# The opening of a two-layer transformer kernel, dealt anew on all engines

## The chip, the cores and the metric

One NeuronCore of a Trainium2 chip runs the whole kernel. The metric is the device time of one execution in microseconds (us). The kernel before took 1875.94 us, the median of three runs (1875.61 to 1876.31).

## The reference

The input is x, 32 sequences of 256 tokens by 256 channels, and one condition vector of 256 per sequence. Two layers follow each other, all in fp32:

```python
# layer 0
h = silu(c @ t_w1 + t_b1); scale, shift = split(h @ t_w2 + t_b2)      # one such net per norm
nx = rmsnorm(x) * w_norm1 * (1 + scale) + shift
q, k, v = nx @ wq + bq, nx @ wk + bk, nx @ wv + bv                     # 16 heads of 16
q, k = rope(q), rope(k)                                               # t*cos + rotate_half(t)*sin
x = x + softmax(q k^T / 4) v @ wo + bo
nx = ada_rmsnorm(x, second net)
x = x + (gelu(nx @ w_gate) * (nx @ w_up)) @ w_down                     # 1024 hidden
# layer 1
h = gamma(c) * layernorm(x) + beta(c);  attention without rope;  out = attn @ Wp + bp + x
x = gamma(c) * layernorm(out) + beta(c) + out
```

## The kernel before, in words

A job is one sequence in one layer: jobs 0 to 31 are layer 0, 32 to 63 layer 1. Each matmul of a projection is done as three in a rounded fp32 type: the operand a is split into a high part (a rounded copy, by ScalarE) and a low part (a minus high, by VectorE), and `exact` adds high*high, low*high and high*low (L288 to L290). So every weight that is used this way must first be loaded into a staging tile, rounded by ScalarE (`high_weights`, wh, L1165) and subtracted by VectorE (`low_weights`, wl, L884). Weight 0 is the attention's, 1, 2 and 3 are w_gate, w_up and w_down of the FFN, each 128 x 2048. There are two staging tiles: weights 0 and 2 share one, 1 and 3 the other. They lie in the memory that later holds hid_h and hid_l, the halves of the FFN's hidden values.

All engines run lists written out by hand; only semaphores order them against each other. PE, VectorE, ScalarE, GpSimd and SP (which issues most DMAs) each have their own list. The work is pipelined in steps. Step i has 8 slots (two heads each). In slot sl PE makes `scores(i, sl)` into s_pair (L342), VectorE takes the row maxima (`maxima`, L725); PE makes the transposed scores of job i-1 (`scores_t`, L363) into t_pair, with the maxima subtracted through an extra row, ScalarE takes the exponentials (`exps`, L1179), and PE multiplies by V (`pv`, L374). s_pair and t_pair are single: the next scores wait for the maxima, the next transposed scores for the exponentials. In job 0 alone, odd slots of scores use t_pair.

The way of q and k of a job, for each half t: PE `project_qk` into a bank of d_banks; ScalarE `qk_bias` (L1224); SP `swap`, four DMAs that exchange channel groups into qk_sw (L1615); VectorE `times_cos` (L843) and GpSimd `rope_sum`, a product with the sines (L1513) and a sum (L1517); ScalarE `qk_higher` (L1230); VectorE `qk_lower` (L848); then six DMAs of 128 KB into stack, three for the lower partitions by SP (`build_stack`, L1629) and three for the upper. For jobs 0 to 2 the upper three are issued by ScalarE (`build_stack_upper`, L1161), later all six by SP. `max_turn` on PE, `take_m` on ScalarE and `max_rows` on SP (L1635) bring the maxima into the stack's extra row.

A norm goes `sumsA`, `moments` (VectorE), `rootA` (GpSimd), `scaleA` (VectorE), `turnA` (PE transposes), `affineA`, `norm_highA` (ScalarE), `norm_lowA` (VectorE).

Steps 0, 1 and 2 have lists of their own; from step 3 (`SHARED`) `long_step` is the loop, and from step 35 `short_step`. The FFN of job i-3 runs within step i, so its weights are first used in step 3: PE waits for all three ahead of the loop. In step 0 PE has project_v(1) and bias_row(1) (a bias through the projection) ahead of scores(0, 0). ScalarE rounds weight 1 ahead of job 0's stack, weight 2 between step 0 and its first exponential, weight 3 in slot 6 of step 1. SP issues the loads of weights 2 and 3 with these lines:

```python
            sp.wait_ge(split_l[0], 2)
            sp.wait_ge(row_made, 1)
            sp.dma_start(stage[2], w_all[2]).then_inc(staged[2], 16)
            ...
            sp.wait_ge(split_l[1], 1)
            sp.dma_start(stage[3], w_all[3]).then_inc(staged[3], 16)
```

## Time and profile before

| what | us |
|---|---|
| median of three runs | 1875.94 |
| the profiled execution | 1874.61 |
| its span in the profile | 1872.8 |
| PE busy | 1788.7 (96%) |
| VectorE busy | 1387.8 (74%) |
| ScalarE busy | 1323.1 (71%) |
| GpSimd busy | 447.7 (24%) |

The profile is of one execution. A row of a timeline gives the start, the busy time, the engine, the line of the kernel, the operation, output and input tiles, shapes, the count of merged instructions, and in brackets how long the engine had been idle and which instruction released it. A busy time ends when the result is written, so the next matmul can start before it. PEclk is the granted clock of TensorE as a share of the full one. In a window the DMA share is the mean busy share of 16 engines; overlapping packets can bring it over 1. SPq and ACTq are DMA issues, not transfers.

### The profile page before, as it was taken

The page shows a single profiled execution, that of the slowest core. Times are in us where ns is not written, and L with a number is a line of the kernel's source. Part 1 is how long each engine was busy: PE and PEld are TensorE (multiplying, and loading weights), DVE is VectorE, ACT ScalarE, POOL GpSimd, SP SyncE. Part 2 cuts the span into 40 slices and gives each one's busy share as a digit, 9 for nine tenths or more (in the row PEclk, how much of TensorE's full clock was granted, in tenths as well). Part 3 has the DMA queues.
Part 4 walks back from the last instruction along what each step waited for, and adds up shares of the span by engine and source line. Part 5 has one row for each costly group of instructions (what it writes and reads, how often), then busy time and mean ns, then how long its engine had stood idle before and what let it go on. Part 6 is the DMA issues. An engine that isn't in the chain of part 4 may idle for free.

```text
span 1872.8 us, 45198 instructions
## 1 busy us (share of the span) xinstructions
PE 1788.7 (96%) x17232; PEld 1462.6 (78%) x17232; DVE 1387.8 (74%) x2452; ACT 1323.1 (71%) x2128; POOL 447.7 (24%) x390
## 2 busy tenths in 40 slices
PE   7689999999999999999999998999999999999996
PEld 6458888888888888888888887888777777777773
DVE  5667777777777777777777775566888888888885
ACT  3457777767776777777677765667787878788775
POOL 2303323222323223232323232000211111111113
PEclk8689999999999999999999999999999999999999
DMA  6734454545445454544444454344677777777773
GB/s 172 150 61 84 88 91 81 86 86 96 83 85 95 83 91 87 91 81 86 94 90 84 86 93 92 58 86 78 141 144 149 140 153 136 154 139 147 140 140 80
DMA packets 149831, 196.58 MB, mean 105 GB/s; under 512 B 21554, under 2 KB 90450, under 8 KB 149235
## 3 DMA queue, kind: packets, MB, share of 16 engines
q1 hardware_dynamic: 147410, 191.34, 53.2%
q10 hardware_dynamic: 2208, 2.36, 0.9%
q8 instruction: 140, 2.29, 0.6%
q14 instruction: 73, 0.59, 0.2%
HBM read 49.86 MB, written 25.23 MB: 40 GB/s over the span
## 4 chain that ended last, share of the span: by engine, by line
PE 41%; issue 33%; DMA 10%; SPq 6%; POOL 5%; ACT 3%; DVE 2%; ACTq 0%; POOLq 0%; DVEq 0%
PE d_banks L288 10%; PE d_banks L289 8%; PE d_banks L290 8%; DMA stack<-qk_hl 8%; SPq L1629 5%; PE o_bank L374 5%; PE s_pair L342 4%; PE d_banks L294 3%; PE t_pair L363 2%; DVE mx L725 1%; POOL rstdb L1491 1%; ACT qk_hl L1230 1%; POOL gated L1524 1%; POOL qk_sw L1524 1%; DMA qk_sw<-qk 1%
## 5 line engine op out<-in xcount | busy, mean ns | idle before, releaser
L725 DVE TENSOR_REDUCE mx<-s_pair 128x4 f32<-128x1024 f32 x508 | 620.8, 1222 | 213.8 <-PE s_pair L342 209.2
L1179 ACT ACTIVATE probs<-t_pair 128x1024 f32<-128x1024 f32 x508 | 520.8, 1025 | 252.1 <-PE t_pair L363 246.8
L288 PE MATMUL d_banks<-nbh,wh 128*128 128x256 f32 x1024 | 300.0, 293 | 0.8 <-DVE qk_hl L857 0.7
L289 PE MATMUL d_banks<-nbh,wl 128*128 128x256 f32 x1024 | 288.8, 282 | 0.0
L290 PE MATMUL d_banks<-nbl,wh 128*128 128x256 f32 x1024 | 287.7, 281 | 0.0
L342 PE MATMUL s_pair<-stack 48*128 48x256 f32 x2032 | 258.5, 333 | 26.5 <-DVE mx L725 13.2
L374 PE MATMUL o_bank<-probs,val 128*17 128x256 f32 x4096 | 274.7, 386 | 2.7 <-ACT probs L1179 2.7
L342 PEld LDWEIGHTS s_pair<-stack 48*128 48x128 f32 x2032 | 153.4, 187 | 107.5 <-issue 25.3
L288 PEld LDWEIGHTS d_banks<-nbh,wh 128*128 128x128 f32 x1024 | 193.7, 189 | 33.5 <-issue 29.1
L363 PE MATMUL t_pair<-stack 49*128 49x256 f32 x2032 | 205.0, 280 | 10.4 <-ACT probs L1179 10.2
L289 PEld LDWEIGHTS d_banks<-nbh,wl 128*128 128x128 f32 x1024 | 193.8, 189 | 0.0
L290 PEld LDWEIGHTS d_banks<-nbl,wh 128*128 128x128 f32 x1024 | 193.6, 189 | 0.0
L1513 POOL TENSOR_TENSOR qk_sw<-qk_sw,rope 128x512 f32<-128x512 f32 x64 | 112.4, 1756 | 283.5 <-DMA qk_sw<-qk 283.5
L363 PEld LDWEIGHTS t_pair<-stack 49*128 49x128 f32 x2032 | 159.0, 189 | 12.4 <-ACT probs L1179 9.7
L374 PEld LDWEIGHTS o_bank<-probs,val 128*17 128x17 f32 x4096 | 94.6, 97 | 88.9 <-ACT probs L1179 3.3
L288 PE MATMUL d_banks<-nah,wh 128*128 128x256 f32 x512 | 158.7, 310 | 3.4 <-ACT gated L1258 1.7
L288 PE MATMUL d_banks<-wh,hid_h 128*128 128x256 f32 x512 | 148.2, 289 | 0.0
L290 PE MATMUL d_banks<-nal,wh 128*128 128x256 f32 x512 | 146.6, 286 | 0.0
L289 PE MATMUL d_banks<-nah,wl 128*128 128x256 f32 x512 | 146.3, 286 | 0.0
L289 PE MATMUL d_banks<-wh,hid_l 128*128 128x256 f32 x512 | 144.5, 282 | 0.0
L290 PE MATMUL d_banks<-wl,hid_h 128*128 128x256 f32 x512 | 144.3, 282 | 0.0
L1491 POOL TENSOR_TENSOR rstdb<-msb,mhalf 128x2 f32<-128x2 f32 x64 | 44.9, 702 | 338.0 <-DVE msb L760 189.3
(137 smaller groups left out, 3756.7 us busy)
## 6 DMA issues: line engine op xcount, KB each, us to landing
stack<-qk_hl SPq DMA_DIRECT2D x750, 128.0 KB, 4.7
qk_sw<-qk SPq DMA_DIRECT2D x256, 64.0 KB, 2.0
x_in<-in_x SPq DMA_DIRECT2D x32, 256.0 KB, 3.2
x_res<-in_x SPq DMA_DIRECT2D x32, 256.0 KB, 2.6
mid<-x_rowed SPq DMA_DIRECT2D x32, 256.0 KB, 4.9
mid_n<-x_nrm SPq DMA_DIRECT2D x32, 256.0 KB, 3.2
x_in<-mid_n SPq DMA_DIRECT2D x32, 256.0 KB, 6.2
x_res<-mid SPq DMA_DIRECT2D x32, 256.0 KB, 5.5
```

Of the source, the lines that this page charges most:

```text
L288: mm(o, ah, bh, start=start and k == 0, stop=False, skip_group_check=True)
L289: mm(o, al, bh, start=False, stop=False, skip_group_check=True)
L290: last = mm(o, ah, bl, start=False, stop=stop and k == len(pairs) - 1, skip_group_check=True)
L294: return mm(o, a, ident[:, :], start=True, stop=True, is_transpose=True)
L342: last = mm(banks[par][:, q * S:(q + 1) * S], stack[p0:p0 + ROWS, r, sl, 0, q * P:(q + 1) * P], stack[p0:p0 + ROWS, r, sl, 1, :], start=Tr ...
L363: last = mm(banks[par][:, k * S:(k + 1) * S], stack[p0:p0 + ROWS + 1, r, sl, 1, k * P:(k + 1) * P], stack[p0:p0 + ROWS + 1, r, sl, 0, :], ...
L374: last = mm(o_bank[32 * h:32 * h + HD + 1, 0:S], val[:, j % VALS, k, 4 * g + h, :], probs[:, g % 2, k, h, :], start=k == 0, stop=k == TT - ...
L725: V.tensor_reduce(mx[:, half, :, s::HALF].rearrange("p q c -> p c q"), pair[:, :, :].rearrange("p c (q k) -> p c q k", q=TT), AX_X, ALU.ma ...
L1179: A(probs[:, g % 2, :, h:h + 2, :].rearrange("p k j q -> p j k q"), pair[:, :, :].rearrange("p c (k q) -> p c k q", k=TT), ACT.Exp, scale= ...
L1491: G.tensor_tensor(rstd[1][:, :], ms[1][:, :], mhalf[:, :], ALU.pow).then_inc(n.rstdB, 1)
L1513: G.tensor_tensor(qk_sw[:, t, :, :], qk_sw[:, t, :, :], rope[:, 1:2, :].broadcast_to([P, 2, S]), ALU.mult).then_inc(n.sins, 1)
L1629: sp.dma_start(*stack_piece(j, t, par, piece)).then_inc(n.stack1 if t else n.stack0, 16)
```

## The change

- PE: scores(0, 0) moves behind job 1's q and k projections, ahead of project_v(1); scores(0, 1) and (0, 2) ahead of bias_row(1). Job 0's scores and job 2's projections alternate in a new order. Steps 1 and 2 get lists of their own (`second_step`, `third_step`): turnA(3) goes from step 0 to slot 0 of step 1, project_qk(3, .) to slots 3 and 5. The wait for the weights ahead of the loop is replaced by `weights_ready` at the first use of each.
- VectorE: `rope_first` does all of the rope of job 0's first half, which GpSimd shared; the maxima of job 0 go first in each place, other work behind them. Weight 1's lower part is done in two halves in slots 1 and 5 of step 1, those of weights 2 and 3 in slots 0 to 3 of step 3 (`low_half`), no longer in steps 1 and 2.
- ScalarE: weights are rounded in halves (`high_half`): weight 1 before qk_higher(0, 0) and before qk_higher(1, 0), weight 2 in slots 3 and 6 of step 2, weight 3 in slots 1 and 2 of step 3. affineA(3) and norm_highA(3) move into step 1. The upper stack pieces of (1, 1) and (2, 1) are no longer its own (`UPPER_BY_ACT`); those of (2, 0) move from slot 3 to slot 4 of step 1.
- GpSimd: rope_sum(0, 0) is gone; add_row(0) moves ahead of rope_sum(3, 1).
- SP: the load of weight 2 moves ahead of build_stack(1, 0), that of weight 3 from ahead of swap(3, 0) to ahead of build_stack(3, 0); load_res(0) and load_x(4) move behind build_stack(2, 1) and max_rows(1, 1); max_rows(0, 1) moves ahead of swap(2, 1), and swap(3, 0), swap(3, 1) both stand behind max_rows(1, 0).

The diff, with single lines of context:

```diff
--- before
+++ after
@@ line 36 of before
 SHARED = 3
+UPPER_BY_ACT = ((0, 0), (0, 1), (1, 0), (2, 0))
 LAST_ITERATION = JOBS + 3
@@ line 456 of before
+def weights_ready(c, j, p):
+    if j == 0 and p == 0:
+        pe.wait_ge(split_h[c], 2)
+        pe.wait_ge(split_l[c], 2)
 def gate(j, p):
     wait(pe, n.lowB, j, 1, 1)
+    weights_ready(1, j, p)
     ffn_in(j, take_bank(j, f"G{p}", n.gelued, 4 * j + p + 1), p, wh[1], wl[1], n.gate_made)
     wait(pe, n.lowB, j, 1, 1)
+    weights_ready(2, j, p)
     ffn_in(j, take_bank(j, f"U{p}", n.multed, 4 * j + p + 1), p, wh[2], wl[2], n.up_made)
     wait(pe, n.h_low, j, 4, 2 * part + 2)
+    weights_ready(3, j, tt + part)
     if part == 0:
@@ line 540 of before
-def early_step(i):
+def second_step():
     for sl in range(SLOTS):
-        attend(i, sl)
-        weigh(i, sl)
+        attend(1, sl)
+        weigh(1, sl)
         if sl == 0:
-            max_turn(i - 1, 1)
+            max_turn(0, 1)
+            turnA(3)
+        if sl == 3:
+            project_qk(3, 0)
+        if sl == 4:
+            max_turn(1, 0)
+        if sl == 5:
+            project_qk(3, 1)
+def third_step():
+    for sl in range(SLOTS):
+        attend(2, sl)
+        weigh(2, sl)
+        if sl == 0:
+            max_turn(1, 1)
         if sl == 1:
-            if on(i - 2):
-                o_turn(i - 2)
-            if i == 1:
-                project_qk(i + 2, 0)
+            o_turn(0)
         if sl == 3:
-            if on(i - 2):
-                turn_attn(i - 2)
-            if i == 1:
-                project_qk(i + 2, 1)
+            turn_attn(0)
         if sl == 4:
-            max_turn(i, 0)
-            if on(i - 2):
-                project_out(i - 2)
-        if sl == 7 and on(i - 2):
-            turnB(i - 2)
-            turnA(i + 2)
+            max_turn(2, 0)
+            project_out(0)
+        if sl == 7:
+            turnB(0)
+            turnA(4)
@@ line 625 of before
 project_qk(1, 1)
+scores(0, 0)
 project_v(1)
+pe.wait_ge(mods1, 2)
+scores(0, 1)
+scores(0, 2)
 pe.wait_ge(w1_in[3], 16)
 bias_row(1, [w1_out[:, k, :] for k in range(KT)])
-pe.wait_ge(mods1, 2)
-for sl in range(SLOTS):
-    scores(0, sl)
-    if sl == 1:
-        pe.wait_ge(row_taken, 2)
-        for k in range(4):
-            last = turn(o_bank[0:B, k * P:(k + 1) * P], mod[:, 4 + k // 2, k % 2, :])
-        last.then_inc(gs_turned, 1)
-    if sl == 3:
-        max_turn(0, 0)
-    if sl == 4:
-        project_qk(2, 0)
-    if sl == 6:
-        project_qk(2, 1)
-    if sl == 7:
-        project_v(2)
-        turnA(3)
+scores(0, 3)
+pe.wait_ge(row_taken, 2)
+for k in range(4):
+    last = turn(o_bank[0:B, k * P:(k + 1) * P], mod[:, 4 + k // 2, k % 2, :])
+last.then_inc(gs_turned, 1)
+scores(0, 4)
+max_turn(0, 0)
+project_qk(2, 0)
+scores(0, 5)
+project_qk(2, 1)
+scores(0, 6)
+project_v(2)
+scores(0, 7)
 pe.wait_ge(ones_in, 16 * 2 * STACKS)
 pe.wait_ge(gs_copied, 1)
-for i in range(1, SHARED):
-    early_step(i)
-for c in range(1, 4):
-    pe.wait_ge(split_h[c], 1)
-    pe.wait_ge(split_l[c], 1)
+second_step()
+third_step()
 for i in range(SHARED, SHORT):
@@ line 878 of before
-def low_weights(c):
-    dve.wait_ge(staged[c], 16)
-    dve.wait_ge(split_h[c], 1)
-    V.tensor_tensor(wl[c][:, :], stage[c], wh[c][:, :].bitcast(F32), ALU.subtract).then_inc(split_l[c], 1)
+def low_half(c, half):
+    part = slice(half * WCOLS // 2, (half + 1) * WCOLS // 2)
+    dve.wait_ge(split_h[c], half + 1)
+    V.tensor_tensor(wl[c][:, part], stage[c][:, part], wh[c][:, part].bitcast(F32), ALU.subtract).then_inc(split_l[c], 1)
+def rope_first():
+    dve.wait_ge(n.swapped0, 64)
+    times_cos(0, 0)
+    link(V.tensor_tensor(qk_sw[:, 0, :, :], qk_sw[:, 0, :, :], rope[:, 1:2, :].broadcast_to([P, 2, S]), ALU.mult))
+    dve.wait_ge(n.coss, 1)
+    V.tensor_tensor(qk[:, 0, :, :], qk[:, 0, :, :], qk_sw[:, 0, :, :], ALU.add).then_inc(n.roped, 1)
@@ line 894 of before
             times_cos(2, 0)
+        if sl == 1:
+            low_half(1, 0)
+        if sl == 2:
             norm_lowA(3)
-        if sl == 1:
+        if sl == 3:
             qk_lower(2, 0)
-        if sl == 2:
+        if sl == 4:
             times_cos(2, 1)
-        if sl == 3:
+        if sl == 5:
+            low_half(1, 1)
+        if sl == 6:
             qk_lower(2, 1)
-        if sl == 4:
-            low_weights(2)
-        if sl == 5:
-            times_cos(3, 0)
-        if sl == 6:
-            qk_lower(3, 0)
-        if sl == 7:
-            times_cos(3, 1)
     for sl in range(SLOTS):
-        if sl == 6:
-            moments(0, 1, n.msB, True)
+        maxima(2, sl)
+        if sl == 0:
+            times_cos(3, 0)
+        if sl == 1:
+            norm_o(0)
         if sl == 2:
-            norm_o(0)
-        maxima(2, sl)
-        if sl == 1:
+            qk_lower(3, 0)
+        if sl == 3:
+            times_cos(3, 1)
+            attn_low(0)
+        if sl == 4:
             sumsA(4)
             moments(4, 0, n.msA, True)
-        if sl == 2:
-            qk_lower(3, 1)
-        if sl == 3:
-            attn_low(0)
-            scaleA(4)
-        if sl == 4:
             dve.wait_ge(gs_stored, 16)
             sumsB(0)
-            low_weights(3)
+            qk_lower(3, 1)
         if sl == 6:
+            moments(0, 1, n.msB, True)
+            scaleA(4)
+        if sl == 7:
             scaleB(0)
@@ line 953 of before
                 low_w1(2)
+        if i == SHARED and sl < 4:
+            low_half(2 + sl // 2, sl % 2)
         if sl == 1:
@@ line 1094 of before
 dve.wait_ge(rope_in, 16)
-times_cos(0, 0)
+rope_first()
 norm_lowA(1)
 qk_lower(0, 1)
+maxima(0, 0)
 net_mods(1)
-dve.wait_ge(staged[1], 16)
-dve.wait_ge(split_h[1], 1)
-V.tensor_tensor(wl[1][:, :], stage[1], wh[1][:, :].bitcast(F32), ALU.subtract).then_inc(split_l[1], 1)
+maxima(0, 1)
+maxima(0, 2)
+times_cos(1, 0)
 take_row(1)
-for sl in range(SLOTS):
-    maxima(0, sl)
-    if sl == 0:
-        times_cos(1, 0)
-    if sl == 1:
-        qk_lower(1, 0)
-        dve.wait_ge(gs_turned, 1)
-        V.tensor_copy(gs_part[0:B, :, :],
-                      o_bank[0:B, :].rearrange("b (t n) -> b t n", t=TT)).then_inc(gs_copied, 1)
-    if sl == 2:
-        norm_lowA(2)
-    if sl == 3:
-        times_cos(1, 1)
-    if sl == 4:
-        sumsA(3)
-        moments(3, 0, n.msA, True)
-    if sl == 5:
-        qk_lower(1, 1)
-    if sl == 6:
-        scaleA(3)
+maxima(0, 3)
+norm_lowA(2)
+maxima(0, 4)
+qk_lower(1, 0)
+maxima(0, 5)
+dve.wait_ge(gs_turned, 1)
+V.tensor_copy(gs_part[0:B, :, :], o_bank[0:B, :].rearrange("b (t n) -> b t n", t=TT)).then_inc(gs_copied, 1)
+times_cos(1, 1)
+maxima(0, 6)
+sumsA(3)
+moments(3, 0, n.msA, True)
+qk_lower(1, 1)
+maxima(0, 7)
+scaleA(3)
 second_step()
@@ line 1160 of before
-def high_weights(c):
+def high_half(c, half):
+    part = slice(half * WCOLS // 2, (half + 1) * WCOLS // 2)
     act.wait_ge(staged[c], 16)
-    A(wh[c][:, :], stage[c], ACT.Copy).then_inc(split_h[c], 1)
+    A(wh[c][:, part], stage[c][:, part], ACT.Copy).then_inc(split_h[c], 1)
@@ line 1260 of before
     wait(act, n.down_made, j - 1, 2, 2)
+    if j == 0 and p == 0:
+        act.wait_ge(split_l[2], 2)
     A(hid_h[:, 2 * p:2 * p + 2, :], gate_of(p), ACT.Copy).then_inc(n.h_high, 1)
@@ line 1284 of before
             take_m(0, 1)
+            affineA(3)
+        if sl == 1:
+            norm_highA(3)
+        if sl == 2:
             qk_higher(2, 0)
-        if sl == 1:
-            qk_bias(3, 0)
-        if sl == 2:
-            qk_higher(2, 1)
-        if sl == 3:
-            build_stack_upper(2, 0)
-            qk_bias(3, 1)
         if sl == 4:
             take_m(1, 0)
+            qk_bias(3, 0)
+            build_stack_upper(2, 0)
         if sl == 5:
-            qk_higher(3, 0)
+            qk_higher(2, 1)
         if sl == 6:
-            high_weights(3)
+            qk_bias(3, 1)
@@ line 1307 of before
             take_m(1, 1)
-            build_stack_upper(2, 1)
         if sl == 2:
-            qk_higher(3, 1)
+            qk_higher(3, 0)
         if sl == 3:
+            high_half(2, 0)
             attn_high(0)
             take_m(2, 0)
+        if sl == 5:
+            qk_higher(3, 1)
+        if sl == 6:
+            high_half(2, 1)
         if sl == 7:
@@ line 1346 of before
                 high_w1(1)
+        if i == SHARED and sl in (1, 2):
+            high_half(3, sl - 1)
         if sl == 2 and on(i - 3, 0):
@@ line 1437 of before
 norm_highA(1)
-high_weights(1)
+high_half(1, 0)
 qk_higher(0, 0)
@@ line 1447 of before
 norm_highA(2)
+high_half(1, 1)
 qk_higher(1, 0)
+take_m(0, 0)
 build_stack_upper(1, 0)
-take_m(0, 0)
 qk_bias(2, 0)
 qk_higher(1, 1)
-build_stack_upper(1, 1)
+take_v(2)
 qk_bias(2, 1)
-take_v(2)
-affineA(3)
-norm_highA(3)
-high_weights(2)
 act.wait_ge(mods1, 2)
@@ line 1512 of before
                     ALU.mult).then_inc(n.sins, 1)
-    wait(pool, n.sins, j, 2, t + 1)
+    wait(pool, n.sins, j, 2, t)
     wait(pool, n.coss, j, 2, t + 1)
@@ line 1558 of before
 pool.wait_ge(rope_in, 16)
-for j in range(2):
-    rope_sum(j, 0)
-    rope_sum(j, 1)
+rope_sum(0, 1)
+rope_sum(1, 0)
+rope_sum(1, 1)
 rootA(3)
-for j in range(2, 4):
-    rope_sum(j, 0)
-    rope_sum(j, 1)
+rope_sum(2, 0)
+rope_sum(2, 1)
+rope_sum(3, 0)
 pool.wait_ge(row_taken, 2)
 add_row(0)
+rope_sum(3, 1)
 rootA(4)
@@ line 1625 of before
             wait(sp, n.qk_low, j, 4, 2 * t + 2)
-        for par in (0,) if j < SHARED else (0, 1):
+        for par in (0,) if (j, t) in UPPER_BY_ACT else (0, 1):
             sp.dma_start(*stack_piece(j, t, par, piece)).then_inc(n.stack1 if t else n.stack0, 16)
@@ line 1737 of before
 load_x(3)
+sp.wait_ge(split_l[0], 2)
+sp.wait_ge(row_made, 1)
+sp.dma_start(stage[2], w_all[2]).then_inc(staged[2], 16)
 build_stack(1, 0)
 swap(2, 0)
-sp.wait_ge(split_l[0], 2)
-sp.wait_ge(row_made, 1)
-sp.dma_start(stage[2], w_all[2]).then_inc(staged[2], 16)
 build_stack(1, 1)
+max_rows(0, 1)
 swap(2, 1)
 sp.dma_start(gs_rows, gs_part[0:B, :, :].rearrange("b t n -> b (t n)")).then_inc(gs_stored, 16)
-max_rows(0, 1)
-sp.wait_ge(split_l[1], 1)
-sp.dma_start(stage[3], w_all[3]).then_inc(staged[3], 16)
+build_stack(2, 0)
+max_rows(1, 0)
+swap(3, 0)
+swap(3, 1)
+build_stack(2, 1)
+max_rows(1, 1)
 sp.wait_ge(mods1, 2)
 sp.wait_ge(mods, 1)
-swap(3, 0)
-build_stack(2, 0)
-max_rows(1, 0)
-swap(3, 1)
 load_res(0)
 load_x(4)
-build_stack(2, 1)
-max_rows(1, 1)
-load_res(1)
+sp.wait_ge(split_l[1], 2)
+sp.dma_start(stage[3], w_all[3]).then_inc(staged[3], 16)
 build_stack(3, 0)
 max_rows(2, 0)
+load_res(1)
 for i in range(SHARED, SHORT):
```

## Rows read from the trace of the kernel before

**Rows 1.** Windows by step: length, busy PE, PEld, DVE, ACT, POOL, clock, DMA share, GB/s.
```profile
42.46:63.31 20.85, 11.77 (x79) 9.49 (x79) 15.29 (x23) 2.84 (x7) 6.61 (x5) 0.67 0.76 114
63.31:89.88 26.57, 16.33 (x139) 10.99 (x139) 17.04 (x17) 16.44 (x26) 8.58 (x7) 0.74 0.81 166
89.88:118.99 29.11, 19.98 (x162) 12.44 (x162) 20.00 (x31) 13.99 (x20) 6.12 (x6) 0.73 0.42 79
118.99:153.30 34.31, 33.88 (x307) 28.03 (x307) 22.47 (x40) 25.25 (x39) 5.52 (x5) 0.93 0.42 71
153.30:189.87 36.57, 36.16 (x342) 31.11 (x342) 26.89 (x51) 25.58 (x40) 10.77 (x10) 1.00 0.44 81
```

**Rows 2.** Timeline of PE: start us, us, what [idle before, its releaser].
```profile
37.79 0.36 PE L288 MATMUL d_banks<-wh,nah 128*128 128x256 f32 x1 [1.75 <-ACT qk L1224]
...
42.46 0.51 PE L342 MATMUL s_pair<-stack 48*128 48x256 f32 x4
...
71.22 0.80 PE L363 MATMUL t_pair<-stack 49*128 49x256 f32 x4 [5.32 <-ACT probs L1179]
...
94.72 0.79 PE L342 MATMUL s_pair<-stack 48*128 48x256 f32 x4
...
114.39 0.79 PE L342 MATMUL s_pair<-stack 48*128 48x256 f32 x4 [2.81 <-DVE mx L725]
...
118.99 0.79 PE L342 MATMUL s_pair<-stack 48*128 48x256 f32 x4
```

**Rows 3.** Timeline of ScalarE; ACTq is its queue of DMA issues.
```profile
57.88 0.84 ACT L1224 ACTIVATE qk<-d_banks,vec 128x256 f32<-128x256 f32 x2 [3.38 <-PE d_banks L290]
...
68.34 1.91 ACT L1165 ACTIVATE wh<-stage 128x2048 fp32r<-128x2048 f32 x1 [2.73 <-DMA stage<-in_w_all]
...
70.16 1.00 ACT L1179 ACTIVATE probs<-t_pair 128x1024 f32<-128x1024 f32 x1
...
78.99 0.57 ACTq L1161 DMA_DIRECT2D stack<-qk_hl  x1
...
94.89 1.89 ACTq L1161 DMA_DIRECT2D stack<-qk_hl  x3
```

**Rows 4.** Timeline of VectorE in the opening.
```profile
28.30 1.75 DVE L795 TENSOR_TENSOR nal<-nfA,nah 128x512 fp32r<-128x512 f32 x1
...
38.97 2.29 DVE L1106 TENSOR_TENSOR wl<-stage,wh 128x2048 fp32r<-128x2048 f32 x1
...
43.01 1.23 DVE L725 TENSOR_REDUCE mx<-s_pair 128x4 f32<-128x1024 f32 x1
...
49.61 0.69 DVE L848 TENSOR_TENSOR qk_hl<-qk,qk_hl 128x512 fp32r<-128x512 f32 x1 [2.09 <-ACT qk_hl L1230]
```

**Rows 5.** Timeline of GpSimd, the first rope half.
```profile
27.73 1.77 POOL L1513 TENSOR_TENSOR qk_sw<-qk_sw,rope 128x512 f32<-128x512 f32 x1 [4.29 <-DMA qk_sw<-qk]
...
29.59 1.59 POOL L1517 TENSOR_TENSOR qk<-qk,qk_sw 128x512 f32<-128x512 f32 x1
```

**Rows 6.** Timeline of SP's DMA issues.
```profile
37.67 2.48 SPq L1615 DMA_DIRECT2D qk_sw<-qk  x4
...
61.33 0.55 SPq L1745 DMA_DIRECT2D stage<-in_w_all  x1
```

**Rows 7.** The saturated window, and DMAs in the chain in order of time.
```profile
34.00:49.00 15.00, 9.29 (x52) 7.11 (x51) 9.25 (x23) 4.23 (x10) 4.11 (x3) 0.73 1.07 142
...
39.55 6.11 DMA qk_sw<-qk
...
80.25 6.84 DMA stack<-qk_hl
...
96.13 4.07 DMA stack<-qk_hl
```

**Rows 8.** Timeline of PE: one matmul at each level of the clock.
```profile
55.23 0.41 PE L289 MATMUL d_banks<-nah,wl 128*128 128x256 f32 x1
...
59.17 0.28 PE L290 MATMUL d_banks<-nal,wh 128*128 128x256 f32 x1
```

## The prediction

> **What bounds the kernel now.** I read the busy time by stretch first, cut at the first scores of each step [rows 1]. In step 3 (118.99 to 153.30) PE is busy for 33.88 of 34.31 us, in step 4 for 36.16 of 36.57: from there on TensorE sets the pace, and a step is 36.6 us whatever came before it. The three stretches ahead are another thing: PE is busy 11.77 of 20.85, 16.33 of 26.57 and 19.98 of 29.11 us, at a mean granted clock of 0.67 to 0.74. Here no engine is full; a chain of short waits sets the time. Since the change rewrites only what stands before step 4, and PE's order after it is the same, the question is one number: when do the first scores of step 3 start, now at 118.99 [rows 2]. What they gain is kept to the end one for one, as nothing later waits for a fixed date.
>
> PE's own order of time [rows 2] gives the marks: job 0's first scores at 42.46, step 3 at 118.99, and between them the edges 63.31 and 89.88 at which rows 1 are cut. The largest single hole is in step 1: the second transposed scores (71.22) sat 5.32 us behind ScalarE's first exponential. ScalarE's list [rows 3] says why: ahead of it stands the rounding of the third weight (68.34, 1.91 us), which waited for a load that SP issued only at 61.33 [rows 6]; the exponential came at 70.16, 6.85 us after the step's first scores.
>
> **The change part by part.**
>
> *Job 0's first rope half goes to VectorE.* On GpSimd it took 1.77 and 1.59 us from 27.73 and ended at 31.18 [rows 5]. On VectorE it is three operations of the size that takes 0.69 us at 49.61 [rows 4], one with a wait on its own write (I put 0.1): 27.7 + 2.1 = 29.8. So ScalarE's rounding, VectorE's lower part and the stack's DMAs come 1.4 us earlier; GpSimd is also not in its second product when VectorE wants the lower part, which I count at 0.3. Sum 1.7. What it displaces is norm_lowA(1), which itself took 1.75 instead of 0.69 beside GpSimd and will end near 30.4 as it does now (28.30 + 1.75 is 30.05), so PE's projections behind it stay put.
>
> *First scores ahead of job 1's V.* PE sat idle for 1.75 us, from 36.04, until V(1) at 37.79 [rows 2]. The scores need the stack's first half: 6 pieces of 128 KB, at the 142 GB/s that the saturated stretch 34 to 49 shows [rows 7] 5.5 us. The DMAs start 1.7 us earlier, near 32.3, so the stack is there at about 38.3, not at 36: the scores come at 38.3 (now 42.46) and V(1) behind them waits until then, 0.8 us later than now. Nobody needs it soon: its readers are job 2's norm and V(2).
>
> *Step 0 to step 1.* The swap of job 1 was issued from 37.67 and its last DMA landed 6.11 us after 39.55 [rows 6, 7], which is the saturated queue and not its size; all of it moves 1.7 earlier, to 44.0. But now three maxima stand ahead. VectorE from 41.5 (the first maximum to 40.0, then net_mods, 1.4): slow scores 0.8, two maxima of 1.2 [rows 4], a wait of 0.6 for GpSimd's product, cosine 0.6, row 0.4, PE's fourth scores and its maximum 1.4, the norm 0.6, the next maximum 1.3: 49.6. So qk_lower(1,0) comes when it does now (49.61). The gain comes after it: three maxima (3.6), the copy (0.6), cosine (0.6), sums and moments (1.4), qk_lower (0.6) and 2.4 of waits for PE give 58.8. Now ScalarE holds qk_higher(1,1) behind the bias of job 2, which it could only do at 57.88 [rows 3], and everything behind it waits. **Step 1 starts at 58.8: 4.5 earlier** (bounds 2 and 6: the 1.7 alone with little more, or all waits for PE gone).
>
> *Step 1.* The third weight's rounding leaves ScalarE's list, so the 5.3 us hole closes: ScalarE is through with job 2's bias near 57. VectorE's 2.28 us for a whole lower half (2.29 at 38.97, [rows 4]) becomes two halves of 1.2 in other slots: nothing net. Turning and rounding job 3's norm comes in (PE waits about 1 us for take_m); ScalarE's last whole rounding (1.91) moves out, of which I count 1.8. 26.57 - 5.3 + 1.0 - 1.8 = 20.5, so **step 2 starts at 79.3**, 10.6 earlier. A floor under it: the upper pieces of job 2's stack stay on ScalarE's queue, now behind qk_bias(3,0), at 72; before they went at 78.99 [rows 3] and the last had landed at 87.09 [rows 7], 8.1 us later through a full queue. With less in it I take 5.5: 77.5, just covered by the maxima; with 8.1 it would be 80.1, 0.8 late. Bounds for step 1: 3 less (the hole closes but the stack is late) to 7.5 less.
>
> *Step 2.* Now 29.11. The hole before its second scores (89.88 to 94.72, [rows 2]) was ScalarE's rounding of the fourth weight ahead of two exponentials: 1.9 back. The whole lower half before the seventh maximum (PE waited 2.81, [rows 2]) is gone: 2.3 back. Upper pieces at 94.89 [rows 3] held stack 2's second half until 100.20 [rows 7]; SP now issues all six, from about 80: 0.8 back. Added: two half roundings on ScalarE (0.95 each, half of 1.91) and add_row before GpSimd's last rope sum, which waits for a load issued late: 1.4. 29.11 - 5.0 + 1.4 = 25.5; **step 3 starts at 104.8**. Bounds 1 and 6 less.
>
> *Step 3.* It receives four halves of 1.2 on VectorE and two of 0.95 on ScalarE. VectorE is busy 22.47 of 34.31 us, so 4.8 fits; ScalarE's two fall where PE hands over banks through it, and I count 1.0 on the path. Uncovered they would be 6.7. Against it: the step's mean granted clock is 0.93 [rows 1], which is 4.8 us at the lower of its two levels (1.2 of 2.4 GHz), where a matmul record is 0.41 us long instead of 0.28 [rows 8]; a denser opening could return up to 2. Bounds 2 less to 4 more.
>
> *SP's queue.* The third weight's load (1 MB) moves ahead of job 1's stack, at about 43.5, the fourth's from 72.5 to about 86, ahead of job 3's stack. The third took 7.0 us to land beside other pieces (61.33 to 68.34), which is the most that each can cost the queue; I take 3. Small-packet traffic from 32.3 to step 3 is 7 stack halves of 0.79 MB and 6 swaps of 0.26: 7.1 MB, at 142 GB/s 50 us; with 6 for weights and 4 for x, 60. The queue could be done at 92, with 7 for each load at 100, so it doesn't bind at 104.8, but has only 5 to 12 us of slack.
>
> *The port.* VectorE's norm_lowA beside GpSimd shows what a meeting costs: 1.75 against 0.69, and GpSimd's product 1.77 [rows 4, 5]. Six operations with two inputs come to stand at new places of VectorE's list before step 3 and are in my sums at their undisturbed time: three of the first rope, the two halves of the second weight, job 3's norm. One meeting in four (0.3 each) is 1.5 us, inside the sums above. The Trainium skill (SBUF — State Buffer, the section on its two physically separate sides) says that the port pair is an exclusive lock and the loser blocks for the whole instruction. If every one met a GpSimd operation (1.3 to 1.8) it would be 8 to 9 us; that is a rival below.
>
> **Sum.** 118.99 - 4.5 - 6.1 - 3.6 = 104.8, 14.2 earlier; 1.0 goes back in step 3: 13.2. The profiled execution took 1874.61 (span 1872.8 and 1.8 around it): 1861.4. The median shown, 1875.94, is 1.3 above: 1862.7, said as 1863.
>
> **The rivals.**
> - *The DMA queue becomes the bound.* For: it shows a share of 1.07 from 34 to 49. If the early weight load pushes the swap of job 2 and stack (2,0) back by 3, and the late one stack (3,0) by 3, the gain is 7: 1869. Against: the slack above.
> - *Port collisions on VectorE.* All six meetings at 1.3, less the 1.5 counted: 6 lost, gain 7: 1869. Against: GpSimd is busy 8.58 of 26.57 us in step 1 [rows 1].
> - *The first scores don't move.* If the stack lands only at 42, step 0 is as before and V(1) is 4 us late; gain 13.2 - 4.5 = 8.7: 1867. That would be a change that doesn't do what its first words say.
> - *More than counted.* The clock stays full between the denser matmuls, which gives back 0.13 us a matmul [rows 8] over some 20 on the path, and step 3 is 2 shorter: 4.6 to 5 more, 1858.
> - *Slower.* One mechanism: PE enters step 3 at the lower clock and stays there. Price: 0.41 instead of 0.28 us [rows 8], 0.13 a matmul, in a step with 307 of them [rows 1]. It decides past 102 matmuls (13.2 over 0.13), a third of the step, and gives 1877 at 112. Against: now the lower level lasts 4.8 us of the step, and PE has full work there.
>
> **How the numbers follow.** Forecast 0.60; DMA queue 0.10; port 0.07; first scores 0.06; more than counted 0.13; slower 0.03; 0.01 that all cancels. This kernel's runs tell 0.2% (3.8 us) from no change. The range takes the forecast's own spread (about 5 us, from the bounds of three steps that partly cancel) and reaches to the rivals at 1858 and 1869: 1857 to 1869. Faster 0.95, same 0.02, slower 0.03.
>
> **What would show it.** Right: no exponential released by a weight load; first scores near 38.3; steps 1, 2 and 3 at about 59, 79 and 105; step 4 then 35 us after step 3, and step 5 36.6 after that. Wrong: in steps 1 and 2 scores released by a stack DMA rather than by a maximum (the queue); VectorE's two-input operations at 1.3 or more (the port); step 3 longer than 37 us (the clock or the added halves). The whole forecast falls if step 3 starts after 112.

## The result and the profile after

The changed kernel ran in 1866.4 us (median of 7, 1863.2 to 1875.0), the kernel before in 1877.6 beside it (median of 7, 1875.6 to 1882.9). The ratio is 0.9942, with a 95% interval of 0.9922 to 0.9963: 11 us gained, with 7 to 15 possible. The forecast was 1863 with 1857 to 1869 around it and a gain of 13.2. The profiled execution took 1866.42 us, its span 1864.6.

The windows of the kernel after, cut at the first scores of each step and with the columns of [rows 1]:

```profile
40.05:60.02 19.97, 16.41 (x93) 13.21 (x93) 16.02 (x30) 5.75 (x11) 6.36 (x5) 0.74 0.99 184
60.02:80.35 20.33, 16.50 (x142) 11.37 (x143) 16.48 (x17) 13.22 (x22) 5.09 (x4) 0.75 0.52 96
80.35:107.18 26.83, 19.81 (x163) 12.10 (x163) 19.43 (x32) 14.80 (x22) 9.01 (x8) 0.71 0.73 138
107.18:141.96 34.78, 34.24 (x307) 28.21 (x306) 26.93 (x44) 26.85 (x41) 5.53 (x5) 0.93 0.42 70
141.96:178.37 36.41, 36.10 (x342) 31.12 (x343) 26.50 (x51) 25.55 (x40) 10.70 (x10) 1.00 0.43 81
```

Against [rows 1] the lengths are 19.97 for 20.85 (step 0), 20.33 for 26.57 (step 1), 26.83 for 29.11 (step 2), 34.78 for 34.31 (step 3) and 36.41 for 36.57 (step 4). With the first scores 2.41 earlier, step 3 starts 2.41 + 0.88 + 6.24 + 2.28 = 11.8 us earlier. PE's busy time in step 1 has hardly moved (16.33 and 16.50): what left are its waits.

PE's timeline of the kernel after, as in [rows 2]:

```profile
40.05 0.50 PE L343 MATMUL s_pair<-stack 48*128 48x256 f32 x4 [2.81 <-DMA stack<-qk_hl]
...
60.02 0.51 PE L343 MATMUL s_pair<-stack 48*128 48x256 f32 x4 [2.45 <-DVE mx L739]
...
80.35 0.50 PE L343 MATMUL s_pair<-stack 48*128 48x256 f32 x4 [1.18 <-DVE mx L739]
...
91.00 0.50 PE L343 MATMUL s_pair<-stack 48*128 48x256 f32 x4 [1.56 <-DMA stack<-qk_hl]
...
103.85 1.11 PE L295 MATMUL d_banks<-ident,xn 128*128 128x128 f32 x4 [2.26 <-DVE xn L792]
...
106.16 1.08 PE L295 MATMUL d_banks<-ident,x_in 128*128 128x128 f32 x4 [1.20 <-ACT nfB L1228]
...
107.18 0.79 PE L343 MATMUL s_pair<-stack 48*128 48x256 f32 x4
```

The wait of 5.32 us behind ScalarE's first exponential is gone, and so are the 2.81 ahead of the seventh scores. Steps 1 and 2 start behind a maximum of VectorE. Two waits of step 2 are new: a stack's DMA at 91.00, and the turning of job 0's norm at the step's end (103.85). The 1.20 at 106.16 behind it was there before too, at 117.98.

The opening's times below are those of the first maximum of each step on VectorE (L739 of the kernel after, L725 before), which come 0.5 to 1.5 us behind the scores. They say more than totals do: the identical code from step 4 to the last step took 1669.9 to 1682.2 us in the traces of this study, while from step 0's to step 3's mark the changed opening took 67.4, 67.5 and 69.6 in the three traces that have it unaltered (e6_halves_doubled, after, c_changed_again). The 2.1 us between these three are the yardstick for every difference below, as each experiment has one trace.

| kernel | step 0 mark | lengths of steps 0, 1, 2, 3 | steps 0 to 2 | step 3 mark | steps 4 to 63 | time |
|---|---|---|---|---|---|---|
| before | 43.0 | 20.9, 27.5, 28.5, 34.0 | 76.9 | 119.9 | 1672.8 | 1874.6 |
| after | 40.6 | 20.0, 20.3, 27.1, 34.5 | 67.5 | 108.1 | 1675.5 | 1866.4 |
| e1_round_moved | 41.5 | 22.1, 25.4, 29.9, 33.3 | 77.4 | 118.9 | 1670.6 | 1871.1 |
| e7_load_moved | 41.2 | 22.5, 24.4, 28.6, 34.4 | 75.5 | 116.6 | 1673.3 | 1872.3 |
| e8_load_and_round_moved | 43.4 | 20.8, 23.7, 30.1, 33.3 | 74.5 | 117.9 | 1673.9 | 1873.2 |
| e2_round_and_load_back | 40.3 | 18.7, 26.8, 27.1, 34.6 | 72.5 | 112.8 | 1674.0 | 1869.6 |
| e9_weight2_in_step1 | 41.0 | 18.5, 22.8, 26.7, 33.8 | 68.0 | 109.0 | 1678.1 | 1869.3 |
| e3_first_back | 40.1 | 19.6, 20.0, 26.3, 34.6 | 65.9 | 106.0 | 1676.2 | 1864.9 |
| e4_rope_back | 41.8 | 19.0, 19.9, 27.6, 33.8 | 66.5 | 108.4 | 1669.9 | 1860.2 |
| e5_upper_back | 39.5 | 19.9, 19.7, 27.5, 33.8 | 67.1 | 106.6 | 1670.2 | 1858.7 |
| e6_halves_doubled | 39.8 | 19.9, 19.8, 27.7, 36.7 | 67.4 | 107.3 | 1674.0 | 1866.2 |
| g12_turn_and_stack_first | 40.8 | 19.1, 19.8, 22.8, 34.5 | 61.6 | 102.5 | 1676.5 | 1862.0 |
| g3_all | 40.5 | 19.8, 19.7, 22.5, 34.6 | 61.9 | 102.4 | 1682.2 | 1867.5 |
| c_changed_again | 40.9 | 22.0, 20.4, 27.3, 34.6 | 69.6 | 110.5 | 1677.0 | 1870.1 |

The time in the last column is of the profiled execution alone. The kernel before took 1876.2 beside e1 to e4 and 1872.7 beside e5 to e8 (one run each), so differences of a few us in this column are chance.

### The profile page after: what moved, and what is told of

It is laid out like the page before. It is cut to its first block, busy times and chain, and to the rows that moved or that the text cites. A ratio compares the mean times of both kernels' runs of the same rounds, so it can differ in the third digit from the quotient of the medians.

```text
span 1864.6 us, 45201 instructions
## 1 busy us (share of the span) xinstructions
PE 1790.8 (96%) x17232; PEld 1464.7 (79%) x17232; DVE 1390.5 (75%) x2457; ACT 1324.0 (71%) x2131; POOL 443.6 (24%) x388
## 3 DMA queue, kind: packets, MB, share of 16 engines
q8 instruction: 140, 2.29, 0.6%
q10 hardware_dynamic: 1472, 1.57, 0.6%
## 4 chain that ended last, share of the span: by engine, by line
PE 43%; issue 32%; DMA 10%; SPq 6%; POOL 4%; DVE 2%; ACT 2%; POOLq 0%; ACTq 0%; DVEq 0%
PE d_banks L289 10%; DMA stack<-qk_hl 9%; PE d_banks L290 9%; PE d_banks L291 9%; SPq L1653 6%; PE o_bank L375 5%; PE s_pair L343 5%; PE d_banks L295 4%; PE t_pair L364 2%; DVE mx L739 1%; POOL rstdb L1514 1%; ACT qk_hl L1249 1%; POOL qk_sw L1547 1%; POOL gated L1547 1%; DMA x_in<-mid_n 0%
## 5 line engine op out<-in xcount | busy, mean ns | idle before, releaser
L739 DVE TENSOR_REDUCE mx<-s_pair 128x4 f32<-128x1024 f32 x508 | 621.4, 1223 | 216.7 <-PE s_pair L343 211.5
```

The lines of the kernel that those rows point to most:

```text
L739: V.tensor_reduce(mx[:, half, :, s::HALF].rearrange("p q c -> p c q"), pair[:, :, :].rearrange("p c (q k) -> p c q k", q=TT), AX_X, ALU.ma ...
```

## The experiments

### Step 1: whose are the 6 us?

**Only the rounding moved, in the kernel before (e1_round_moved).**

```diff
             norm_highA(3)
-            high_weights(2)
             act.wait_ge(mods1, 2)
...
                         build_stack_upper(2, 0)
+                        high_weights(2)
                         qk_bias(3, 1)
```

> The kernel before with one edit: ScalarE rounds weight 2 behind its fourth exponential of step 1 and no longer ahead of the first; load, lower part and everything else stay. Theory (the hole was real time): exponential 0 follows its scores at about 64.5, step 1 shrinks from 26.6 to about 21.3 us, step 3 starts near 113.7 instead of 118.99, the execution is 5 us shorter than before. Rival (the hole only covered another wait, the stack of job 2 or GpSimd's rope): step 1 stays above 25, step 3 starts after 117.5, gain under 1.5.

Steps 0 to 2 took 77.4 against 76.9 in the kernel before: nothing, as the rival had it. Step 1 alone was 2.0 shorter, and steps 0 and 2, where nothing was edited, 2.5 longer. The execution as a whole took 1871.1 beside 1876.2, which alone would have passed for the theory's 5 us; the marks don't show it. ScalarE's timeline in this kernel:

```profile
65.04 1.01 ACT L1179 ACTIVATE probs<-t_pair 128x1024 f32<-128x1024 f32 x1
...
75.79 0.63 ACT L1230 ACTIVATE qk_hl<-qk 128x512 fp32r<-128x512 f32 x1 [4.00 <-POOL qk L1517]
```

The exponential came at 65.04 instead of 70.16 [rows 3]: the hole is closed as the sum had it. Then ScalarE waited 4.00 us for the second half of job 2's rope. SP's queue and the chain of waits of the same kernel say why:

```profile
60.84 0.54 SPq L1745 DMA_DIRECT2D stage<-in_w_all  x1
61.43 2.30 SPq L1629 DMA_DIRECT2D stack<-qk_hl  x3
63.82 2.87 SPq L1615 DMA_DIRECT2D qk_sw<-qk  x4
...
66.10 6.46 DMA qk_sw<-qk
```

The swap of 4 times 64 KB is issued from 63.82 and its last transfer takes 6.46 us, behind the third weight's 1 MB and three pieces of the stack. The hole of 5.3 us had covered most of this. So in step 1 two chains stood beside each other, nearly equal: load, rounding, exponential; and load, swap, rope, stack.

**Only the load moved (e7_load_moved), and both (e8_load_and_round_moved), in the kernel before.**

```diff
+            sp.dma_start(stage[2], w_all[2]).then_inc(staged[2], 16)
             build_stack(1, 0)
             max_rows(0, 0)
             swap(2, 0)
-            sp.dma_start(stage[2], w_all[2]).then_inc(staged[2], 16)
```

The load's two waits go with it; e8 has the edit of e1 beside it.

> The kernel before with one edit: SP issues weight 2's load ahead of job 1's stack instead of behind the swap of job 2; its rounding stays ahead of the first exponential. Theory (load and rounding place are worth something only together with the swaps that the load delays): the first exponential comes near 67 (rounding no longer waits, but still 1.9 in front), the swaps of job 2 land 2 to 3 earlier, step 1 falls from 27.5 to about 23, step 3 starts 3 to 5 earlier. Rival (the place of the load changes only the first exponential): step 1 near 24.5 but step 2 gives it back, under 2 in all.

> The kernel before with both edits: load early, and rounding behind the fourth exponential. Theory (together they free the hole and the swap): step 1 about 21, from first scores to step 3 about 70 to 71 instead of 76.9. Rival (SP's own list, which puts job 3's swap ahead of job 2's stack, is what holds step 1): above 75.

The load alone gave 1.4 us over steps 0 to 2, which is inside the spread, and both gave 2.4, which is hardly outside it; step 1 went from 27.5 to 24.4 and 23.7, and 1.7 and 1.4 of that were not there over the three steps. In the whole neither was faster than the kernel before beside it (1872.3 and 1873.2 for 1872.7). The theory had 70 to 71 for both and is wrong, and 74.5 doesn't reach its rival's 75 either. The swap of job 2's second half shows how little the load's place does for the queue. SP's and GpSimd's timelines of e7:

```profile
63.07 2.47 SPq L1615 DMA_DIRECT2D qk_sw<-qk  x4
...
70.33 1.27 POOL L1513 TENSOR_TENSOR qk_sw<-qk_sw,rope 128x512 f32<-128x512 f32 x1 [2.64 <-DMA qk_sw<-qk]
```

From the first issue to GpSimd's product, which the swap releases, it is 7.3 us here and 7.2 in e8, where it was 8.8 in e1 and in the kernel before. VectorE's timeline of e8 shows what else was left in step 1:

```profile
75.85 1.22 DVE L725 TENSOR_REDUCE mx<-s_pair 128x4 f32<-128x1024 f32 x1
78.53 2.29 DVE L884 TENSOR_TENSOR wl<-stage,wh 128x2048 fp32r<-128x2048 f32 x1 [1.47 <-ACT wh L1165]
80.74 1.22 DVE L725 TENSOR_REDUCE mx<-s_pair 128x4 f32<-128x1024 f32 x1
```

The maximum at 75.85 is followed by the next only at 80.74: the whole lower half waits 1.47 us for ScalarE's whole rounding and then takes 2.29.

**Both put back, in the changed kernel (e2_round_and_load_back).**

```diff
             qk_bias(2, 1)
+            high_half(2, 0)
+            high_half(2, 1)
             act.wait_ge(mods1, 2)
...
-                    if sl == 3:
-                        high_half(2, 0)
...
-                    if sl == 6:
-                        high_half(2, 1)
...
-            sp.dma_start(stage[2], w_all[2]).then_inc(staged[2], 16)
             build_stack(1, 0)
             max_rows(0, 0)
             swap(2, 0)
+            sp.dma_start(stage[2], w_all[2]).then_inc(staged[2], 16)
```

> The changed kernel with weight 2 as before: its load behind the swap of job 2 and both its roundings ahead of the first exponential. Theory: the load lands near 65, the first exponential comes near 67 instead of 60.9, step 2 starts near 86 instead of 80.35, step 3 near 113 instead of 107.2. Rival (rounding early costs only its own 2.0 us, the load isn't late): step 3 near 109.

Step 1 went from 20.3 to 26.8, steps 0 to 2 from 67.5 to 72.5, and step 3's mark from 108.1 to 112.8, as the theory had it. ScalarE's timeline of this kernel shows the old hole again, larger:

```profile
63.83 2.00 ACT L1184 ACTIVATE wh<-stage 128x1024 fp32r<-128x1024 f32 x2 [6.26 <-DMA stage<-in_w_all]
65.73 1.00 ACT L1198 ACTIVATE probs<-t_pair 128x1024 f32<-128x1024 f32 x1
```

**The early load kept, weight 2's halves in step 1 (e9_weight2_in_step1).** First ScalarE's list of step 1, then VectorE's; the same calls go from ScalarE's step 2 and VectorE's step 3.

```diff
+                    if sl == 3:
+                        high_half(2, 0)
+                        high_half(2, 1)
...
                     if sl == 4:
+                        low_half(2, 0)
+                        low_half(2, 1)
                         times_cos(2, 1)
```

> The changed kernel with weight 2's four half roundings in step 1 (both of ScalarE in slot 3, both of VectorE in slot 4) instead of steps 2 and 3; weight 3 stays in step 3. Theory (where VectorE's 2.4 us stand matters: they lie between maxima of a step whose scores wait for each maximum): step 1 grows from 20.1 (mean of four traces) by 3 to 4, steps 2 and 3 together fall by 1 or less, so step 4 starts 2 to 3 later than 142. Rival (only the load and the swaps mattered): step 1 within 1 of 20.1.

Step 1 took 22.8, 2.5 more than in the changed kernel and 4 less than in e2. Steps 2 and 3, relieved of these halves, were 0.4 and 0.7 shorter, steps 0 to 2 together came to 68.0, inside the spread of the changed opening, and step 4's mark to 142.8 for 142.6. The theory had it 2 to 3 later: the halves lengthen step 1, but nothing of that is seen behind it. What follows from the five: no single edit carries step 1's 6 us. Load and rounding in their old places cost the changed kernel 6.5 in step 1 and 5.0 over steps 0 to 2 (e2; 2.9 against its second trace), while mending both in the kernel before gives 3.8 and 2.4 (e8). The rest hangs on the other edits, which weren't tried one by one. The order of SP's swaps and stacks, which was e8's rival, stays open.

### The first scores and job 0's rope

**Job 1's V and the bias row ahead of the first scores again (e3_first_back).**

```diff
-            scores(0, 0)
             project_v(1)
-            pe.wait_ge(mods1, 2)
-            scores(0, 1)
-            scores(0, 2)
...
             bias_row(1, [w1_out[:, k, :] for k in range(KT)])
+            pe.wait_ge(mods1, 2)
+            scores(0, 0)
+            scores(0, 1)
+            scores(0, 2)
             scores(0, 3)
```

(and on VectorE net_mods and take_row ahead of the maxima.)

> The changed kernel with the first scores where they were: PE makes V(1) and the bias row ahead of scores 0 to 3 of job 0, VectorE its modulations and the row copy ahead of the maxima. Theory (my sum: the early scores carry the gain of step 0): first scores near 43, step 1 starts near 62.5 instead of 60.0, step 3 near 109.5. Rival (PE's projections of job 2 and the rope of job 1 set step 1, not the scores): first scores near 43 but step 1 within 0.7 of 60.0 and step 3 within 1 of 107.2.

Nothing was lost. PE's timeline of this kernel:

```profile
37.83 1.02 PE L320 MATMUL o_bank<-x_nrm,oT 128*128 128x256 f32 x4
38.78 0.69 PE L321 MATMUL o_bank<-oT,gated 1*128 1x256 f32 x2
39.57 0.50 PE L343 MATMUL s_pair<-stack 48*128 48x256 f32 x4
```

V and the bias row fit whole into the time in which the changed kernel's PE waits for the stack, and the scores came at 39.57, not later than its 40.05. The theory, first scores near 43, is wrong: here the order is worth nothing.

It isn't always so. In twelve of the fourteen traces the first scores come 5.5 to 5.8 us after ScalarE has issued the last upper piece of the stack, in either order; in the kernel before and in e8 it is 7.2 and 7.1. Windows from V(1) to the first scores, of the kernel before and of e1, whose code is the same up to there:

```profile
37.79:42.46 4.67, 4.67 (x18) 3.60 (x18) 3.40 (x9) 1.84 (x4) 0.00 (x0) 0.63 1.06 139
```

```profile
37.74:40.84 3.10, 3.10 (x19) 2.38 (x20) 3.03 (x9) 0.95 (x3) 0.00 (x0) 1.00 1.01 134
```

In the kernel before PE had stood 1.75 us ahead of V(1) [rows 2] (1.31 in e1), its granted clock in this stretch was 0.63 and V(1) with the bias row took 1.57 us longer than in e1 at 1.00, so the scores came later than the stack. So the old order costs 0 when PE makes V(1) at full clock, and about 1.5 in an execution such as the profiled one. With the scores first, that can't hold them up.

**Job 0's first rope half on GpSimd again (e4_rope_back).**

```diff
-            rope_first()
+            times_cos(0, 0)
...
+            rope_sum(0, 0)
             rope_sum(0, 1)
```

(GpSimd's wait for the product's event goes with it.)

> The changed kernel with job 0's first rope half on GpSimd again (product and sum there, cosine on VectorE). Theory (the stack's landing sets the first scores): the stack's upper pieces are issued 0.9 later, near 33.1 instead of 32.2, first scores near 41 instead of 40.05, step 3 up to 0.9 later. Rival (first scores carry on nothing): first scores later, but step 3 within 0.3 of 107.2.

The first scores came at 40.99 and the upper pieces were issued from 33.27, where the changed kernel has 40.05 and 32.22; the theory had near 41 and 33.1. So of the 2.4 us that the first scores gained in the profiled pair, the rope is 0.9 to 1.0, and 1.5 is the late V(1) of the kernel before. The 0.9 isn't seen behind step 0: step 3's mark is 108.4 for 108.1 and step 4's 142.2 for 142.6, as the rival had it.

### The rest of the edits

**All upper stack pieces on ScalarE's queue (e5_upper_back).**

```diff
-UPPER_BY_ACT = ((0, 0), (0, 1), (1, 0), (2, 0))
+UPPER_BY_ACT = ((0, 0), (0, 1), (1, 0), (1, 1), (2, 0), (2, 1))
```

(and the two calls of `build_stack_upper` in ScalarE's list.)

> The changed kernel with the upper stack pieces of (1, 1) and (2, 1) on ScalarE's queue again, as before. Theory (0.8 was counted for it): these pieces go out later by ScalarE's place in its list, near 84 instead of 82 to 86 on SP, so scores (2, 4) come within 1 of 91.0; from first scores to step 3 between 67 and 69 (67.5 in the changed kernel). Rival (SP's issue of 0.64 us a piece is the bound there, two queues are faster): 66 or less.

Steps 0 to 2 took 67.1, as in the changed kernel (67.5): who issues the upper three doesn't matter here. The lower three still stood behind both swaps in SP's list, and the fifth scores of step 2 still waited for a stack's DMA, 2.41 us at 88.96. Its time of 1858.7 is the lowest profiled one, but the lead of 7.7 over the changed kernel's is 1.1 in the start, 0.4 in steps 0 to 2, 0.7 in step 3 and 5.3 in steps 4 to 63, whose code is the same.

**The rounding of step 3 done twice (e6_halves_doubled).** Each half is computed a second time into the same place, so the output is the same.

> The changed kernel in which each of the halves in step 3 is computed twice (4 more of 1.2 us on VectorE, 2 more of 0.95 on ScalarE). Theory (1.0 of step 3 is theirs, on ScalarE's side): step 3 grows from 34.5 by 1 to 2. Rival A (hidden, the step was set by PE): within 0.3 of 34.5. Rival B (on the path whole): by 4 or more.

Four halves of 1.2 and two of 0.95 more, 6.7 us of work, made step 3 36.7 long, 2.2 more than in the changed kernel and 2.9 more than in e5 and e4. About a third to two fifths of the added work shows, a little over the 1 to 2 of the theory and well under rival B's 4. Before and after differ by less: the four traces with the old step 3 give 33.3 to 34.4 (mean 33.7), the eight with its halves unaltered 33.8 to 34.6 (mean 34.4), so the halves cost about 0.6, not the 1.0 counted. The second set is dearer than the first.

### A version that goes on from there

The profile after names two waits in step 2. **g12_turn_and_stack_first** turns job 4's norm ahead of job 0's (which waits for VectorE's scaleB) and issues job 2's second stack half ahead of job 3's second swap (PE's list, ScalarE's and SP's, in this order; g3_all adds e3's edit):

```diff
                     if sl == 7:
-                        turnB(0)
                         turnA(4)
+                        turnB(0)
...
-                        affineB(0)
                         affineA(4)
+                        affineB(0)
...
             swap(3, 0)
-            swap(3, 1)
             build_stack(2, 1)
+            swap(3, 1)
             max_rows(1, 1)
```

> The changed kernel with two swaps of order: at the end of step 2 job 4's transposes and affine come ahead of job 0's (they share one bank, and job 0's wait for VectorE's scaleB), and SP issues job 2's second stack half ahead of job 3's second swap. Theory: from scores (2, 7) to step 3 falls from 6.8 to about 4.7 and scores (2, 4) come 1 to 1.5 earlier; from first scores to step 3 64.5 instead of 67.3, and 2 to 3 us less in the whole. Rival (another wait takes their place, scaleB's own or the stack of job 3): less than 1.

> The same two swaps of order, and V(1) and the bias row again ahead of the first scores (the order before). Theory (the first scores wait for the stack's DMA anyway, so PE may as well do V and the row in that time): first scores at 40 as now, step 0 0.5 to 1 shorter, from first scores to step 3 near 64, about 1862 in the whole. Rival (the early scores do carry something): 1 to 2 longer than the kernel with the two swaps alone.

> The changed kernel once more on the same chip as a control. Theory and rival alike: from first scores to step 3 within 1 of 67.5, the whole 11 to 13 us under the kernel before; what differs between its traces is the spread that the other verdicts must be read with.

All three ran beside each other with the kernel before (1877.9, median of 11). g12: 1861.4 (median of 4, 1858.7 to 1865.8), ratio 0.9915 (0.9897 to 0.9932). g3_all: 1865.7 (median of 6), 0.9931 (0.9914 to 0.9947). The changed kernel again: 1864.4 (median of 4, 1861.8 to 1870.1), 0.9924 (0.9907 to 0.9941). Step 2 is 22.8 and 22.5 instead of 27.1 and 27.3, far outside any spread, and step 3 starts at 102.5 and 102.4. Steps 0 to 2 took 61.6 and 61.9, where 64.5 and 64 were expected. In the totals the intervals overlap: 3 us between g12 and the changed kernel, where step 3's marks have 5.6 and 8.0. PE's timeline of g12:

```profile
88.44 0.50 PE L343 MATMUL s_pair<-stack 48*128 48x256 f32 x4 [1.32 <-DVE mx L739]
...
98.21 1.11 PE L295 MATMUL d_banks<-ident,x_in 128*128 128x128 f32 x4
100.52 1.09 PE L295 MATMUL d_banks<-ident,xn 128*128 128x128 f32 x4 [1.20 <-ACT nfA L1214]
101.54 0.79 PE L343 MATMUL s_pair<-stack 48*128 48x256 f32 x4
```

The fifth scores come at 88.44, released by a maximum and no longer by the stack, and one wait of 1.20 between the turnings is left of 3.46. Which of the two edits gives how much wasn't tried by itself. Of the versions timed more than once g12 has the lowest median; with the intervals as wide as they are, it isn't shown faster in the whole than the changed kernel.

## Why the prediction was right or wrong, point by point

**Direction, size and place: right.** 1866.4 lies in the range, 3.7 above the sum's 1862.7; 1.6 of it is that the kernel before ran at 1877.6, not at the 1875.9 that the point started from, and 2.0 that the gain was 11.2, not 13.2. By the windows it came where it was put, ahead of step 3, and stayed as a difference: step 4 starts 11.3 earlier, step 5 11.5. By part it was 3.3, 6.2 and 2.3 for the 4.5, 6.1 and 3.6 of the sum, and 0.5 given back for 1.0. The direction and the place were reasoned; that the total came within 2 us also took some luck, as will be seen at steps 0 and 1.

**First scores at 38.3: missed, 40.05.** The rope itself came as worked out: 29.22 + 0.69 is 29.9 (29.8 forecast). Two steps failed. One is "GpSimd is also not in its second product when VectorE wants the lower part". It was in that of the next half. VectorE's and then GpSimd's timeline of the kernel after:

```profile
29.22 0.69 DVE L906 TENSOR_TENSOR qk<-qk,qk_sw 128x512 f32<-128x512 f32 x1
...
30.68 1.51 DVE L862 TENSOR_TENSOR qk_hl<-qk,qk_hl 128x512 fp32r<-128x512 f32 x1 [0.16 <-ACT qk_hl L1249]
```

```profile
30.18 1.45 POOL L1536 TENSOR_TENSOR qk_sw<-qk_sw,rope 128x512 f32<-128x512 f32 x1 [6.15 <-DMA qk_sw<-qk]
```

Freed of the first half, GpSimd begins the second at 30.18, and the lower part took 1.51 for 0.69: it ends at 32.19, which is 0.56 after GpSimd's product ended at 31.63. In the kernel before norm_lowA ended at 30.05, 0.55 after GpSimd's product at 29.50 [rows 4, 5]. That is what an engine that stands still until the other is through would show. The Trainium skill (SBUF — State Buffer, the section on the two sides) has the port pair as an exclusive lock; the trace agrees. So of the 1.7 that the DMAs were to start earlier about 0.9 came: ScalarE issued its first upper piece at 32.22 for 33.09. The other step is the transfer, in the chain of waits of the kernel after:

```profile
33.78 6.23 DMA stack<-qk_hl
...
85.60 5.35 DMA stack<-qk_hl
```

The last piece alone took 6.23 from its issue, and from ScalarE's first issue at 32.22 to the landing at 40.01 it is 7.8, where 5.5 was put for all six. In e1, in the old order, it is 7.8 as well (33.03 to 40.84): the DMAs' time was sized by bytes and rate alone, without the 2.2 us of issues ahead of the last piece. The recorded figures don't fit each other either. 1.7 before ScalarE's 33.09 is 31.4 and not 32.3, and 32.3 with 5.5 is 37.8 and not 38.3. So the start that the forecast names was met, by a wrong subtraction and a lost 0.8 that cancel, and the miss of 1.75 is the transfer's. Of the 4.2 that the first scores were to gain, 1.7 was the earlier DMAs and the other 2.5 their new place in PE's order. In the profiled pair they measure 0.9 and 1.5, and in e3 the place is worth nothing.

**Step 0: 19.97, forecast 58.8 - 38.3 = 20.5; its start and end 1.75 and 1.2 later.** The gain to step 1's scores was 3.3, not 4.5.

**Step 1: 20.33, forecast 20.5. Right in size**, partly by luck: the five runs show that its terms don't hold one by one. It wrote the hole as 5.3 given back by the rounding; in e1 the rounding alone takes 2.0 off the step and nothing off steps 0 to 2, as the swap behind the load is as late. The prediction had the load's move as a risk to the queue of up to 7 us each; what it missed is that job 2's second swap was waiting there. GpSimd's timeline of the kernel after:

```profile
67.32 1.27 POOL L1536 TENSOR_TENSOR qk_sw<-qk_sw,rope 128x512 f32<-128x512 f32 x1 [3.46 <-DMA qk_sw<-qk]
```

The swap issued from 63.36 is there at 67.3; in e1 the one issued from 63.82 was there at 72.6 (66.10 + 6.46). From issue to arrival it is 4.0 for 8.8, and moving the load gives 1.6 of these 4.9 us (e7, e8). The windows around the swap's issue and arrival, of the kernel after and of e8, show what else differs:

```profile
63.00:68.00 5.00, 4.10 (x34) 2.34 (x32) 3.95 (x4) 3.58 (x5) 1.54 (x2) 0.50 0.50 92
```

```profile
63.80:71.00 7.20, 5.74 (x35) 4.61 (x34) 4.99 (x5) 5.05 (x10) 2.86 (x3) 0.61 1.12 158
```

In e8 job 1's second stack half goes out right ahead of the swap (SP from 61.54) and the DMA engines are full; in the kernel after SP began it at 57.49 and their share is 0.50. This is read from the traces; no run moves the stack half alone. PE, ScalarE and VectorE wait for no DMA in this step.

**Step 2: 26.83, forecast 25.5.** 2.3 of the 3.6 came. A move that the sum put at nothing cost more than the 1.3 missing: job 0's scaleB goes from slot 6 to slot 7, behind the last maximum. VectorE's timelines of the kernel before and of the kernel after:

```profile
114.25 1.36 DVE L778 TENSOR_SCALAR xn<-x_mids,rstdb 128x256 f32<-128x256 f32 x2
115.53 1.21 DVE L725 TENSOR_REDUCE mx<-s_pair 128x4 f32<-128x1024 f32 x1
```

```profile
101.20 1.23 DVE L739 TENSOR_REDUCE mx<-s_pair 128x4 f32<-128x1024 f32 x1
102.35 1.45 DVE L792 TENSOR_SCALAR xn<-x_mids,rstdb 128x256 f32<-128x256 f32 x2
```

GpSimd's timeline of the kernel after has job 1's add_row beside it:

```profile
102.12 1.26 POOL L1524 TENSOR_TENSOR x_res<-x_res,row 128x512 f32<-128x512 f32 x1 [0.58 <-DMA x_res<-in_x]
```

The scaleB takes 1.45 for the 0.61 that the same two instructions take at 136.75, but it took 1.36 in the kernel before too, so the meeting is old and the later place is new: PE stood 2.26 for it, where before it stood for none. The 1.20 for the next affine is in both. The add_row that the prediction meant, job 0's, ran at 91.62 after 7.43 us of waiting for its load, and no wait of PE's in step 2 is released through it; the term of 1.4 for it and the two half roundings was put in the wrong place. The 0.8 given back by SP's issue of the upper pieces didn't come either. SP's timeline of the kernel after:

```profile
69.58 2.70 SPq L1653 DMA_DIRECT2D stack<-qk_hl  x3
...
75.87 6.41 SPq L1639 DMA_DIRECT2D qk_sw<-qk  x8
82.38 3.83 SPq L1653 DMA_DIRECT2D stack<-qk_hl  x6
```

VectorE had made the lower part by 78.97, but SP was in eight issues of a swap until 82.28, and the stack landed at 90.95 where PE waited for it. The "from about 80" of the prediction was 82.4: the queue that it named for other steps wasn't gone through for this one. g12 mends both, and step 2 is 4.4 shorter by the marks.

**Step 3: +0.5, forecast +1.0.** Right in kind: the halves are mostly hidden (e6). VectorE's busy time went from 22.47 to 26.93, 4.5 of the 4.8 put. The mean clock of 0.93 is the same, so nothing of "more than counted" came.

**The rivals.** The queue as a bound: no, though its sign, scores released by a stack's DMA, came once, at 91.00 for 1.56 us, and by SP's order of issues rather than by the weights. The port: of the six operations named, job 3's norm took 1.68 us (at 67.46) and one half 1.36 (at 75.42); the meeting that cost 0.8 on the way to the first scores was of a seventh, the lower part. The first scores don't move: they did, by 2.4 us, about 0.9 by the rope and 1.5 by the place in PE's order. Slower: PE's clock in step 3 is unchanged.

**What stays open.** The gain at step 4 is 11.3 us in the profiled pair and the time only 8.2 apart; the steps from 4 on took 2.7 more (1675.5 for 1672.8). Since the same code varies by 12 us among the traces and the medians of seven are 11.2 apart, I take it for chance; a small cost that a denser opening leaves behind in the loop isn't excluded.
